# Attention value sums: moved by transfers, added and scaled on GpSimd, instead of turned by TensorE

**Profile.** The page is one execution under the profiler, slowest core; times in us unless marked ns, Lnnn a source line. Parts: engine busy times, 40 slices in busy tenths (PEclk is TensorE's granted clock), DMA queues, the critical chain, the costliest instruction groups (busy, mean ns, idle before and its releaser), DMA issues. The chain is left out here.

```text
span 3107.4 us, 99055 instructions
## 1 busy us (share of the span) xinstructions
PE 2964.5 (95%) x27826; PEld 1262.1 (41%) x27826; DVE 2504.2 (81%) x2663; ACT 2436.4 (78%) x4786; POOL 428.1 (14%) x1275
## 2 busy tenths in 40 slices
PE   6989999999999999999999999999999999989998
PEld 3423333333333333333333333333333333378887
DVE  5699999999999999999999999999999999321111
ACT  5268898898988998888898898988888898822221
POOL 0001111111111111111111100011111111013231
PEclk9889999999999999999999999999999999999999
DMA  6212222222222222222221111111112122135553
GB/s 195 74 30 46 46 46 46 46 46 46 45 45 41 43 43 46 46 46 46 46 46 46 45 45 41 43 43 46 46 46 46 46 46 46 70 114 212 210 205 128
DMA packets 90445, 204.62 MB, mean 66 GB/s; under 512 B 30881, under 2 KB 68007, under 8 KB 72231
## 3 DMA queue, kind: packets, MB, share of 16 engines
q1 hardware_dynamic: 83498, 187.89, 24.7%
q0 software_dynamic: 6912, 16.28, 1.5%
HBM read 182.59 MB, written 22.85 MB: 66 GB/s over the span
## 5 line engine op out<-in xcount | busy, mean ns | idle before, releaser
L828 DVE TENSOR_REDUCE chunk_max<-ring 128x1 f32<-128x1024 f32 x2048 | 2364.8, 1214 | 172.4 <-PE ring L480 166.1
L700 ACT ACTIVATE big<-st 128x512 f32<-128x512 f32 x4096 | 2190.6, 596 | 159.3 <-PE st L471 101.3
L512 PE MATMUL pv<-big,v_unit 128*32 128x256 f32 x16384 | 1310.1, 391 | 66.4 <-POOL v_unit L961 46.2
L480 PE MATMUL ring<-keys,queries 48*128 48x512 f16 x4096 | 1256.6, 385 | 13.7 <-DVE chunk_max L828 11.3
L471 PE MATMUL st<-queries,keys 51*128 51x512 f16 x4096 | 1256.7, 382 | 10.6 <-issue 8.5
L471 PEld LDWEIGHTS st<-queries,keys 51*128 51x128 f16 x4096 | 340.7, 93 | 890.3 <-issue 794.6
L512 PEld LDWEIGHTS pv<-big,v_unit 128*32 128x32 f32 x16384 | 326.5, 108 | 705.8 <-issue 692.1
L480 PEld LDWEIGHTS ring<-keys,queries 48*128 48x128 f16 x4096 | 352.2, 93 | 54.8 <-DVE chunk_max L828 42.9
L990 POOL TENSOR_TENSOR wide<-o_sum,inv_sum 128x64 f32 (+1 forms) x128 | 37.5, 293 | 1710.6 <-DVE inv_sum L835 1698.5
L727 ACT ACTIVATE big<-ring,b_sb 128x256 f32<-128x256 f32 x184 | 77.0, 470 | 241.4 <-PE ring L603 241.4
L603 PE MATMUL ring<-big,v_all 128*128 128x256 f32 x736 | 164.7, 382 | 0.8 <-DVE big L919 0.8
(11 more groups left out here) (107 smaller groups left out, 906.2 us busy)
## 6 DMA issues: line engine op xcount, KB each, us to landing
keys<-k_parts SPq DMA_DIRECT2D x256, 256.0 KB
v_all<-w SPq DMA_DIRECT2D x46, 1024.0 KB, 7.1
keys<-k_parts SPq DMA_DIRECT2D x256, 128.0 KB
queries<-q_parts SPq DMA_DIRECT2D x256, 32.0 KB
queries<-max_rows SPq DMA_DIRECT2D x384, 1.0 KB
x_sb<-x SPq DMA_DIRECT2D x4, 1024.0 KB, 9.7
token_rows<-wide SPq DMA_DIRECT2D x4, 1024.0 KB, 4.6
q_parts<-wide SPq DMA_DIRECT2D x32, 128.0 KB
```

The source lines that it names most:

```text
L480: ins = nc.tensor.matmul(ring[:, c % 2, half, :], queries[0:SPLIT_ROWS, t, qt * P:(qt + 1) * P], keys[0:SPLIT_ROWS, t, kc * KCHUNK + half ...
L512: last = nc.tensor.matmul(pv[c:c + VCOL, lo:hi], v_unit[:, t, j, :], probs[:, j % PBUFS, lo:hi], start=(j < 4 and half == 0), stop=(j >= K ...
L700: nc.scalar.activation(probs[:, j % PBUFS, :], st[:, (1 + item) % STBUFS, :], ACT.Exp, scale=0.25).then_inc(st_taken, 1)
L828: nc.vector.tensor_reduce(chunk_max[:, t, c // NKC, c % NKC:c % NKC + 1], ring[:, c % 2, :, :].rearrange("p a b -> p (a b)"), axis=X_AXIS, ...
```

**Timings so far.**

| | before |
|---|---|
| median of 3 runs | 3110.71 us (3109.51 to 3111.7) |
| profiled execution | 3109.28 us, span 3107.4 us |
| PE busy | 2964.5 us (95%) |
| DVE busy | 2504.2 us (81%) |
| ACT busy | 2436.4 us (78%) |
| POOL busy | 428.1 us (14%) |
| granted TensorE clock, 1200 to 1800 us | 1.00 of full speed |

**Task.**

```python
def attn(x, Wqkv, bqkv, Wout, bout):            # x: (1, 4096, 256), 16 heads of 16 features
    q, k, v = split(x @ Wqkv + bqkv)             # per head
    scores = einsum('bqhd,bkhd->bhqk', q, k) / sqrt(16)
    a = softmax(scores, axis=-1)
    return einsum('bhqk,bkhd->bqhd', a, v).reshape(b, s, e) @ Wout + bout

xn = layernorm(x)
# ffn: each token goes to the one of 8 experts with the highest router score
return x + attn(xn, ...) + ffn(xn, wr, br, w1, b1, w2, b2)
```

**Patch.** The block of values is 32 columns with the last 16 all ones, so that each group of `pv` holds 16 rows of value sums and 16 equal rows of exponential sums. SyncE moves each of these eight blocks of 16 rows by 512 queries to 128 partitions by 64 queries (`o_in`). GpSimd adds the four groups in two operations and, after VectorE's reciprocal of 128x64, multiplies. The result, features by queries, is stored to `o_rows` in device memory and read back as `oT` for the projections, which so need no turn by TensorE and no copy by ScalarE. The mid-step item holds the maxima alone. The projections use four PSUM banks instead of two.

```diff
-VCOL = 32
-O_COLS = QT * VCOL
+VCOL = 2 * D
+GROUPS = P // VCOL
+QG = P // D
+QW = QB // QG
...
+        o_rows = nc.dram_tensor("o_rows", (H, D, S), F32).ap()
...
-        o_sum = sb("o_sum", [P, QT, D + 1])
-        inv_sum = sb("inv_sum", [P, QT])
+        o_in = sb("o_in", [P, 2, GROUPS, QW])
+        o_pairs = sb("o_pairs", [P, 2, 2, QW])
+        o_sum = sb("o_sum", [P, 2, QW])
+        inv_sum = sb("inv_sum", [P, QW])
+        o_out = sb("o_out", [P, QW])
...
-        oT = sb("oT", [P, 2, KH, P])
+        oT = wide[:, :, :].rearrange("p t e -> p (t e)").rearrange("p (k s) -> p k s", k=KH)
...
+            def load_sums(s):
+
+                wait_alone(sp, pairs_summed, s - 1, sp_turns)
+                wait_alone(sp, pv_copied, s, sp_turns)
+                for g in range(GROUPS):
+                    for part in range(2):
+                        row = g * VCOL + part * D
+                        sp.dma_start(o_in[:, part, g, :], pv_sb[row:row + D, :]).then_inc(sums_loaded, 16)
+
+            def store_rows(s):
+
+                wait_alone(sp, o_scaled, s, sp_turns)
+                u = s - 1
+                head = u >> 3 if isinstance(u, int) else (u >> 3) & 15
+                sp.dma_start(o_rows[bass.ds(head, 1), :, bass.ds((u & 7) * QB, QB)].rearrange("h d q -> (h d) q"),
+                             o_out[:, :]).then_inc(o_stored, 16)
...
                         load_unit(s + 1, 1 - t, LOW, b_loaded[1 - t])
+                    if sums:
+                        load_sums(s)
 
                     wait_alone(sp, st_taken, aux_item(s) + 1, sp_turns)
                     for n in range(SHIFTS):
                         sp.dma_start(queries[SHIFT_AT + n:SHIFT_AT + n + 1, 1 - t, :].rearrange("a (q c) -> a q c", q=QT),
                                      max_rows[n * QT:(n + 1) * QT, 1 - t, :]).then_inc(b_loaded[1 - t], 16)
+                    if sums:
+                        store_rows(s)
...
+            load_sums(UNITS - 1)
+            store_rows(UNITS - 1)
+
+            def load_rows(b):
+                wait(sp, o_stored, DMA * (UNITS - NQB + b + 1))
+                for k in range(KH):
+                    sp.dma_start(oT[:, k, b * QB:(b + 1) * QB],
+                                 o_rows[k * QG:(k + 1) * QG, :, b * QB:(b + 1) * QB].rearrange("h d q -> (h d) q")).then_inc(oT_loaded[b], 16)
+
+            for b in range(NQB - 1):
+                load_rows(b)
+            load_sums(UNITS)
+            store_rows(UNITS)
+            load_rows(NQB - 1)
...
-                if sums:
-                    pe_wait(pv_copied, s)
-                    for qt in range(QT):
-                        last = nc.tensor.matmul(st[:, slot, qt * VCOL:(qt + 1) * VCOL], pv_sb[:, qt * P:(qt + 1) * P],
-                                                stack[:, :], start=True, stop=True)
-                if maxima:
-                    pe_wait(parts_ready, s + 2)
-                    last = nc.tensor.transpose(st[:, slot, O_COLS:O_COLS + P // 2].bitcast(F16)[0:SHIFTS * QT, 0:P],
-                                               max_parts[:, :], identh[:, :])
-                last.then_inc(st_full, 1)
+                pe_wait(parts_ready, s + 2)
+                nc.tensor.transpose(st[:, slot, 0:P // 2].bitcast(F16)[0:SHIFTS * QT, 0:P],
+                                    max_parts[:, :], identh[:, :]).then_inc(st_full, 1)
...
-            for n in range(TILES):
-                wait(pe, ot_copied, n - 1)
-                if n == 0:
-                    pe.wait_ge(out_scaled, UNITS)
-                for k in range(KH):
-                    last = nc.tensor.transpose(bank(n % 2)[:, k * P:(k + 1) * P], attn_out[:, n, k * P:(k + 1) * P], ident[:, :])
-                last.then_inc(ot_ready, 1)
-                if n:
-                    project(n - 1)
-            project(TILES - 1)
+            for n in range(TILES):
+                pe.wait_ge(oT_loaded[n // QT], KH * DMA)
+                wait(pe, proj_added, n - 3)
                 for k in range(KH):
-                    last = nc.tensor.matmul(bank(2 + n % 2)[:, 0:E], oT[:, n % 2, k, :], wout_sb[:, k, :],
+                    last = nc.tensor.matmul(bank(n % 4)[:, 0:E], oT[:, k, n * P:(n + 1) * P], wout_sb[:, k, :],
                                             start=(k == 0), stop=(k == KH - 1))
                 last.then_inc(proj_ready, 1)
...
                 wait(act, pv_done, NBATCH * s)
-                if not (isinstance(s, int) and s < 2):
-
-                    wait(act, st_full, item_base(s - 1) + AUX_ITEM + 1)
+                wait(act, sums_loaded, O_LOADS * (s - 1))
                 nc.scalar.activation(pv_sb[:, :], pv[:, :], ACT.Copy).then_inc(pv_copied, 1)
...
-                wait(dve, st_taken, aux_item(s) + 1)
-                nc.vector.reciprocal(inv_sum[:, :], o_sum[:, :, D]).then_inc(inv_ready, 1)
+                wait(dve, o_summed, s)
+                nc.vector.reciprocal(inv_sum[:, :], o_sum[:, 1, :]).then_inc(inv_ready, 1)
...
             def scale(s):
 
-                if isinstance(s, int) and s == 1:
-                    pool.wait_ge(xn_stored, 4 * 16)
+                wait_alone(pool, sums_loaded, O_LOADS * s, pool_turns)
+                nc.gpsimd.tensor_tensor(o_pairs[:, :, :, :], o_in[:, :, 0:2, :], o_in[:, :, 2:4, :], ALU.add).then_inc(pairs_summed, 1)
+                wait_alone(pool, pairs_summed, s, pool_turns)
+                nc.gpsimd.tensor_tensor(o_sum[:, :, :], o_pairs[:, :, 0, :], o_pairs[:, :, 1, :], ALU.add).then_inc(o_summed, 1)
+                wait_alone(pool, o_summed, s, pool_turns)
+                wait_alone(pool, o_stored, DMA * (s - 1), pool_turns)
                 wait_alone(pool, inv_ready, s, pool_turns)
-                u = s - 1
-                nc.gpsimd.tensor_tensor(attn_out[:, bass.ds((u & 7) * QT, QT), bass.ds(((u >> 3) & 15) * D, D)],
-                                        o_sum[:, :, 0:D], inv_sum[:, :].unsqueeze(2).to_broadcast([P, QT, D]), ALU.mult).then_inc(out_scaled, 1)
+                nc.gpsimd.tensor_tensor(o_out[:, :], o_sum[:, 0, :], inv_sum[:, :], ALU.mult).then_inc(o_scaled, 1)
```

More of the change, by code:

```diff
@@ L79, in aux_item, with exp_item @@
     return 0 if isinstance(step, int) and step == -1 else item_base(step) + AUX_ITEM
+def exp_item(step, j):
+    return j if isinstance(step, int) and step == UNITS - 1 else j + (1 if j >= AUX_ITEM else 0)
 def build(nc, x, w_qk, w_vr, b_qk, b_vr, w_out, b_out, w1, b1, w2, b2,
-          c_ident, c_identh, c_before, c_ones, c_heads, c_stack, c_shift, c_route, c_tokens, out):
+          c_ident, c_identh, c_before, c_ones, c_heads, c_shift, c_route, c_tokens, out):
     ctx = ExitStack()
@@ L104, in build @@
         big = sb("big", [P, KH * S])
-        xn, attn_out = wide, wide
+        xn = wide
         xnT = big[:, :].rearrange("p (k s) -> p k s", k=KH)
@@ L166, in build @@
         heads = sb("heads", [P, P])
-        stack = sb("stack", [P, VCOL])
         col_sums = sb("col_sums", [P, 4])
@@ L236, in build @@
         parts_ready = sem("parts_ready")
+        sums_loaded = sem("sums_loaded")
+        pairs_summed = sem("pairs_summed")
+        o_summed = sem("o_summed")
         inv_ready = sem("inv_ready")
-        out_scaled = sem("out_scaled")
+        o_scaled = sem("o_scaled")
+        o_stored = sem("o_stored")
+        oT_loaded = [sem(f"oT_loaded{n}") for n in range(NQB)]
         v_unit_ready = sem("v_unit_ready")
         bias_added = sem("bias_added")
-        ot_ready = sem("ot_ready")
-        ot_copied = sem("ot_copied")
         proj_ready = sem("proj_ready")
@@ L270, in build @@
         SUM_STORES = ((0, CH), (CH, 2 * CH), (2 * CH, 3 * CH), (3 * CH, TILES - 2), (TILES - 2, TILES))
-        W_LOADS = 15
+        W_LOADS = 14
         W_BLOCK = 4 * DMA
@@ L274, in build @@
         B_LOADS = (4 + SHIFTS) * DMA
+        O_LOADS = 2 * GROUPS * DMA
         block = ctx.enter_context(nc.Block())
@@ L285, in _ @@
             sp.dma_start(heads[:, :], c_heads).then_inc(w_loaded, 16)
-            sp.dma_start(stack[:, :], c_stack).then_inc(w_loaded, 16)
             sp.dma_start(wvr_sb[:, :, :], w_vr.rearrange("(k p) n -> p k n", p=P)).then_inc(w_loaded, 16)
@@ L341, in _, with step @@
                 load_unit(u, u, LOW, b_loaded[u])
-            def step(i, t, exp=True, ahead=True, first=False):
+            def load_sums(s):
[11 more added lines that the diff above has]
+                             o_out[:, :]).then_inc(o_stored, 16)
+            def step(i, t, exp=True, ahead=True, first=False, sums=True):
                 s = 2 * i + t
@@ L359, in step @@
                                      max_rows[n * QT:(n + 1) * QT, 1 - t, :]).then_inc(b_loaded[1 - t], 16)
-            step(-1, 1, first=True)
-            step(0, 0, first=True)
+                    if sums:
+                        store_rows(s)
+            step(-1, 1, first=True, sums=False)
+            step(0, 0, first=True, sums=False)
             step(0, 1)
@@ L453, in _ @@
```

(69 more changed lines are left out.)

**Outcome.** Change in run time: -2.5%.

| | before | after |
|---|---|---|
| median | 3110.11 us (3108.96 to 3111.7, 4 runs) | 3032.43 us (3029.44 to 3035.17, 4 runs) |
| ratio to before | | 0.975, 95% interval 0.9733 to 0.9767 |
| profiled span | 3107.4 us | 3031.0 us |

What follows compares the result with a forecast made beforehand. DVE, PE and ACT, nearly equally loaded, were taken to bound a step of 19.0 us: 100 us saved over some 126 steps plus about 10 at the end, less 5, gives 3005 us, range 2970 to 3085.

Steps and rivals of the forecast that it cites:

- eight TensorE passes over the copied value sums: Middle of each attention step: they hold PE for 1.0 us, the ring runs dry and DVE waits 0.99 us.
- The step: Attention loop: a step falls from 19.8 to 19.0 us, 0.8 saved, over some 126 steps 100 us.
- the reciprocal: On DVE in each step: 64 columns instead of 4, counted within DVE's 18.75 us after the change.
- VectorE's work for a step: DVE in each attention step: about 18.65 us before the change, 18.75 after it with the wider reciprocal.
- an allowance of 0.25 us: Attention step: put at 19.0 us over DVE's 18.75, since PE (near 18.3) and ACT are close.
- The chain of transfers: From ACT's copy of the sums to DVE's reciprocal: takes 11 to 12 us, with 12.0 available, so just fits.
- The feared 3 us of lateness for pieces of 256 bytes: Eight transfers per step: 3 us longer, DVE stalls over 2 us, step 21 us, time 3240 us; slower given 0.12.
- The end of the attention: Behind the last step: 28 of 32 projection tiles, 22 us, run while the last sums arrive; about 10 us saved.
- 5 had been held back for what follows: Sum of the savings: 5 us taken back from 110 us for what follows.

**Why the prediction held, and where its sum was off.**

**The direction and the cause were right.** The prediction said that eight TensorE passes over the copied value sums hold the engine for 1.0 us in the middle of each of 128 steps, so that VectorE's maxima run dry, and that this comes back when they go. This is the main cause of the 78 us (3110.1 to 3032.4 us). With only these passes, and the wait of ScalarE that protects their input, put back into the changed kernel it took 3140.7 us, 108 us more; with only the passes taken out of the kernel before it took 3003.7 us, 106 us less. The step moves by 0.87 us in the one (19.20 to 20.07) and by 0.83 us in the other (19.82 to 19.00), a little under the 1.08 us for which the profile shows the passes busy. VectorE's wait in the middle of the step was 0.99 us and is 0.17 us.

**The step was put at 19.0 us and is 19.20: the term mis-sized is the reciprocal.** The prediction gave it 0.1 us more for 64 columns instead of 4. It takes 546 ns instead of 167, 0.38 us more. With the reciprocal cut back to 4 columns the changed kernel took 3008.3 us and its step 19.01 us. So this one operation cost 24 us of the gain. The added 60 columns took 379 ns, 6.3 ns each, where the maxima take 1147 ns for 1024 columns, 1.1 ns each. The Trainium skill, page "VectorE: DVE Perf Modes", section "Walkthrough: the 8-slice pipeline in each mode", says that the reciprocal is an iterated divide in the pipe with a repeat count of 8. The trace fits this in that the reciprocal's price per column is several times that of the maxima, here 5.6 times.

**Some of the numbers came out by chance.** VectorE's work for a step was put at 18.75 us and measures 18.8 us, but from two errors that cancel: it was 18.5 us before the change where 18.65 had been counted, and the reciprocal added more than the 0.1 us allowed. From there the prediction went to 19.0 us by an allowance of 0.25 us for three engines of nearly the same load, an estimate without a row behind it; the step lies 0.44 us above VectorE's work. With the small reciprocal that work is 18.46 us and the step lies 0.55 us above it. So the step doesn't follow from VectorE's work and a fixed allowance: it matters where in the step an operation stands.

**Not all of the 0.38 us is paid, and idle time elsewhere did not pay for it.** In the kernel before, where VectorE waited 1.3 us in each step, the same wider reciprocal cost 23 us (3132.6 against 3109.5 us measured beside it, step 20.01 instead of 19.82); in the changed kernel it costs 24 us. Both are 0.19 us a step. The reciprocal stands just ahead of the chunk whose ring slot TensorE needs at the start of the next unit, and the idle time lies behind the middle item, so it can't be spent there. In every second step TensorE pauses at that spot by some 0.45 us anyhow, which hides the reciprocal; in the others it shows with 0.35 us. The mean of 0 and 0.35 is 0.18, close to the 0.19 measured.

**The chain of transfers fits, as predicted, and not by the terms predicted.** It was put at 11 to 12 us from ScalarE's copy with 12.0 to be had. It takes 9.7 us in the step looked at: SyncE needs 1.1 us until it is free, which the prediction did not count, issues the eight in 5.5 us, the last lands within 1.7 us where 4 were assumed, and the two additions take 1.4 us with their wait. The reciprocal waited for them in 5 steps of 128: twice in the loop, by 0.3 and 0.6 us, and in the last three steps, where VectorE has no more maxima to take. The feared 3 us of lateness for pieces of 256 bytes did not come. The Trainium skill, page "DMA: Bandwidth & Descriptors", section "Why small descriptors are slow (HBM only)", says that transfers from SBUF to SBUF do not suffer the penalty of small pieces. The trace fits this: these landed in 2.2 us from issue as the median; no run moved the same blocks in larger pieces.

**The end of the attention was to give 10 us and gave none.** The prediction reasoned that 28 of the 32 projections run while the last sums make their way. They did not at first: TensorE filled the four banks and waited 10.07 us, as VectorE, in order, stood at the last reciprocal. But that wait is not what held the end. With it removed by moving that reciprocal behind 14 additions, all projections ran through in 27.9 us and the kernel took 3033.5 us, the same. From the last value copy to the first step of the experts it was 79.3 us before (2676.82 to 2756.14), is 79.5 us, and was 79.4 us in that run. The missed step is the order on SyncE: it waits for the last rows, then issues the expert weights and the stores, and from the first store to the experts it takes 21 to 22 us, with the transfer engines full. With the reciprocal behind 28 additions the stores began 12 us later, counted from the last value copy, and the kernel took 3042.4 us. In the kernel before, the weights were issued some 40 us ahead of the first store, while the attention still ran; the change put them behind the last rows, directly ahead of the stores. Whether issuing them early again would give the 10 us was not tested.

The sum, put right: 81 us from 125 steps, none from the end, and some 3 us lost around them: 78 us where 105 were forecast. Of the missing 27 us the steps make 19 (81 us where 100 were counted; the reciprocal's 24 us are more than that) and the end 10; against these stand 2 us, as 5 had been held back for what follows and 3 were lost. Those 3 us are of the size by which the stages ahead of the third step differ between the runs, 190.5 to 196.3 us, and say nothing of the change.

**What to carry to other kernels.**

Work that is moved off the busiest engine comes back changed in shape: price it per column on the engine that takes it, above all a reciprocal: for 128x64 it took 546 ns where it took 167 for 128x4. Keep it in the layout with the fewest columns where the engine is the next to bound. An engine's idle time pays for new work only if it lies between that work and the one who waits for it; look at which buffer the work delays before calling it free. Behind a loop, follow the queue that issues the stores before counting an overlap of matmuls as a gain, and look at what a new transfer pushes back in that queue: here 4 MB of weights.

**What was not expected of the hardware.**

- A VectorE reciprocal costs 6.3 ns for each further column (167 ns at 4, 546 ns at 64), about 5.6 times a column of the maxima.
- Eight transfers of 32 KB between partitions of SBUF, in pieces of 256 bytes, landed 2.2 us behind their issue, while the keys and queries of coming units went through the same queue. Their issue, 5.47 us for the eight, was the longer part.
- GpSimd's two additions (729 and 454 ns) did not slow the maxima on VectorE beside them: six maxima took 6.88 us before and after.
